# Second edge loop of a graph network: one of 64 gathered tiles moves from an indirect DMA to single-row DMAs of ScalarE

## What was changed

In each turn of the second loop GpSimd gathers 63 tiles and leaves out the last one, slot 63. ScalarE brings the 128 rows of that slot: it loads source numbers from SBUF into four registers at a time, and issues one DMA of one row (512 bytes) for each, its address taken from the register. It does 20 rows ahead of each of the turn's first six copies, 8 ahead of the seventh and none ahead of the eighth. The source numbers come as one row of 128 values by two DMAs of ScalarE per turn, from a new flat input `src_flat`. TensorE waits, ahead of a turn's last pair, for the rows of both kinds. A set of semaphores of an earlier stage is shared instead of doubled (`x_loaded` for `x_again`).

```diff
+LOADS = 4
+ACT_ROWS = (20, 20, 20, 20, 20, 20, 8, 0)
+def row_gather(eng, to, table, rows, at, n, top, landed):
+    for a in range(at, at + n, LOADS):
+        regs = [eng.alloc_register(f"row{next(NUMBERS)}") for _ in range(LOADS)]
+        eng.load(regs, rows[0:1, a:a + LOADS])
+        for m, r in enumerate(regs):
+            v = eng.snap(r, min_val=0, max_val=top)
+            eng.dma_start(to[a + m:a + m + 1, :], table[bass.ds(v, 1), :]).then_inc(landed, 16)
+        for r in regs:
+            eng.free_register(r)
...
+                act_rows = sb("act_rows", [1, P], i32)
+                act_half = sum(ACT_ROWS[:3])
+                ends_at = [16 * (sum(ACT_ROWS[2 * n:2 * n + 2])) for n in range(4)]
+                def landed_in(q):
+                    return 16 * (2 * GT - (q == PPL - 1))
...
@@ SyncE
-                                    sp.wait_ge(l1_gathered[n], 16 * 2 * GT * (i + 1))
-                                sp.nop(nofuse=True)
+                                    sp.wait_ge(l1_gathered[n], landed_in(n) * (i + 1))
+                                    sp.nop(nofuse=True)
...
@@ GpSimd
-                                for j in range(GT):
+                                for j in range(GT - (s == GPL - 1)):
                                     pool.indirect_dma_start(G[:, s, j, :], None, h2_tab,
...
@@ TensorE
-                            pe.wait_ge(l1_gathered[q], 16 * 2 * GT * (i + 1))
+                            pe.wait_ge(l1_gathered[q], landed_in(q) * (i + 1))
+                            if q == PPL - 1:
+                                for n in range(4):
+                                    pe.wait_ge(act_landed[n], ends_at[n] * (i + 1))
...
@@ ScalarE
+                        def srcs(i, h):
+                            a, b = ((0, act_half), (act_half, P))[h]
+                            act.dma_start(act_rows[0:1, a:b], row(src_flat)[:, bass.ds(i * (GPL * GE) + GPL * GE - P + a, b - a)]
+                                          ).then_inc(act_srcs[h], 16)
+                        srcs(0, 0)
+                        srcs(0, 1)
                         def step(i, q):
                             p = PPL * i + q
+                            last = isinstance(i, int) and i == L1I - 1
+                            if ACT_ROWS[q]:
+                                if q == 0 or q == 3:
+                                    act.wait_ge(act_srcs[q // 3], 16 * (i + 1))
+                                    act.nop(nofuse=True)
+                                row_gather(act, G[:, GPL - 1, GT - 1, :], h2_tab, act_rows, sum(ACT_ROWS[:q]), ACT_ROWS[q], NP - 1,
+                                           act_landed[q // 2])
+                                if q == 2 and not last:
+                                    srcs(i + 1, 0)
+                                if q == 6 and not last:
+                                    srcs(i + 1, 1)
                             act.wait_ge(pair_done, p + 1)
                             nc.scalar.activation(A[:, q // OCT, :, q % OCT, :].rearrange("p b (u w) -> p b u w", u=2),
...
```

More of the change, by code:

```diff
@@ L3 @@
 from contextlib import ExitStack
+from itertools import count
 P = 128
@@ L21 @@
 BEHIND = 11
+LOADS = 4
+NUMBERS = count()
+ACT_ROWS = (20, 20, 20, 20, 20, 20, 8, 0)
 def after(eng, sem, n):
@@ L27, in after, with gnn @@
         eng.wait_ge(sem, n)
+def row_gather(eng, to, table, rows, at, n, top, landed):
[7 more added lines that the diff above has]
+            eng.free_register(r)
 def there(k):
     return not (isinstance(k, int) and k < 0)
-def gnn(nc, x, dst, first, last, src_cols, dst_cols, next_cols, type_cols, w, W1, b1, W2, b2, U1, c1, U2, c2,
+def gnn(nc, x, dst, first, last, src_cols, src_flat, dst_cols, next_cols, type_cols, w, W1, b1, W2, b2, U1, c1, U2, c2,
         basis, comp_t, root, bias, out, n_real):
@@ L811, in rows @@
                 return xa[:, k * CH:(k + 1) * CH, :]
-            x_again = [sem(f"x_again{n}") for n in range(NCH)]
             wts_loaded = sem("wts_loaded")
@@ L837, in _ @@
                     for k in range(NCH):
-                        sp.dma_start(rows(k), x_rows[:, k * CH:(k + 1) * CH, :]).then_inc(x_again[k], 16)
+                        sp.dma_start(rows(k), x_rows[:, k * CH:(k + 1) * CH, :]).then_inc(x_loaded[k], 16)
                     for k in range(NCH):
@@ L847, in _ @@
                     for k in range(NCH):
-                        pool.wait_ge(x_again[k], 16)
+                        pool.wait_ge(x_loaded[k], 32)
                         nc.gpsimd.tensor_tensor(rows(k), rows(k), c2b[:, :].unsqueeze(1).to_broadcast([P, CH, D]), ALU.add).then_inc(x_offset, 1)
@@ L960, in gnn @@
         l1_added = sem("l1_added")
+        act_landed = [sem(f"act_landed{n}") for n in range(4)]
+        act_srcs = [sem(f"act_srcs{n}") for n in range(2)]
         sum_sems = [l1_consts, l1_iota, consts_kept, *kinds_loaded, *l1_idx_loaded, *l1_gathered, types_hot, coef_step, hot_ready, sel_ready, pair_done,
-                    sums_copied, l1_added]
+                    sums_copied, l1_added, *act_landed, *act_srcs]
         def sum_edges(tag):
@@ L996, in sum_edges @@
                 idxs = sb("idxs1", [P, GPL, GT], i32)
+                act_rows = sb("act_rows", [1, P], i32)
+                act_half = sum(ACT_ROWS[:3])
+                ends_at = [16 * (sum(ACT_ROWS[2 * n:2 * n + 2])) for n in range(4)]
+                assert sum(ACT_ROWS) == P
+                def landed_in(q):
+                    return 16 * (2 * GT - (q == PPL - 1))
                 psA = ps("psA1", [P, BANKS, 2 * NB * W])
@@ L1312, in _ @@
                     sp.wait_ge(out_stored, 16 * NCH)
-_INS = ['x', 'dst', 'first', 'last', 'src_cols', 'dst_cols', 'next_cols', 'type_cols', 'w', 'W1', 'b1', 'W2', 'b2', 'U1', 'c1',
+_INS = ['x', 'dst', 'first', 'last', 'src_cols', 'src_flat', 'dst_cols', 'next_cols', 'type_cols', 'w', 'W1', 'b1', 'W2', 'b2', 'U1', 'c1',
         'U2', 'c2', 'basis', 'comp_t', 'root', 'bias']
@@ L1341 @@
         'x': np.pad(x, ((0, n_pad - n), (0, 0))), 'dst': np.pad(dst_pad, (1, 0), constant_values=-1),
-        'first': dst_pad[::GE], 'last': dst_pad[GE - 1::GE], 'src_cols': columns(padded(src, 0)), 'dst_cols': columns(dst_pad),
+        'first': dst_pad[::GE], 'last': dst_pad[GE - 1::GE], 'src_cols': columns(padded(src, 0)), 'src_flat': padded(src, 0), 'dst_cols': columns(dst_pad),
         'next_cols': columns(np.pad(dst_pad, (0, 1), constant_values=-1)[1:]), 'type_cols': columns(padded(kind, 0)),
```

## What the kernel has to compute

```python
h = relu(layernorm(x))
x = x + L0(h, edge_weight, src, dst, ...)     # messages by a two-layer network, segment_max over dst
h = relu(layernorm(x))
W = (w_comp @ weight.reshape(B, I * O)).reshape(R, I, O)      # B = 4 bases, R = 8 edge types
msg = einsum('ni,rio->nro', h, W)[src, edge_type]
agg = segment_sum(msg, dst, num_segments=12500)
x = x + relu(h @ root_weight + agg + bias)
```

## The kernel as it stood

| what | value |
|---|---|
| measured time, median of 3 runs | 8190.63 us (8182.25 to 8192.45) |
| span of the profiled execution | 9683.0 us |
| TensorE busy | 6106.0 us (63%) |
| VectorE busy | 3925.0 us (41%) |
| ScalarE busy | 911.4 us (9%) |
| GpSimd busy | 6065.9 us (63%) |
| ScalarE by 40 slices of the span | 3111111111111111111131000000000000000001 |
| GpSimd by 40 slices of the span | 4666666666666666666646666666666666666664 |

### One profiled run, no edit

The page is one execution under the profiler, slowest core; times in us unless marked ns, Lnnn a source line. Parts: engine busy times, 40 slices in busy tenths (PEclk is TensorE's granted clock), DMA queues, the critical chain, the costliest instruction groups (busy, mean ns, idle before and its releaser), DMA issues. The chain is left out here.

```text
span 9683.0 us, 98708 instructions
## 1 busy us (share of the span) xinstructions
PE 6106.0 (63%) x23786; PEld 4063.2 (42%) x23786; DVE 3925.0 (41%) x6979; ACT 911.4 (9%) x1485; POOL 6065.9 (63%) x6297
## 2 busy tenths in 40 slices
PE   5777777777777777777774455555455555544555
PEld 4444544445444444544453333333333333333333
DVE  4444444444444444444452333333333333333333
ACT  3111111111111111111131000000000000000001
POOL 4666666666666666666646666666666666666664
PEclk7777777777777778777886666666667666766677
DMA  5222222222332233323231111111111111111112
GB/s 153 80 80 81 79 81 80 80 81 79 81 80 80 79 81 81 81 79 81 79 98 43 47 46 46 47 46 47 47 45 47 46 46 47 46 47 47 46 47 61
DMA packets 517379, 646.42 MB, mean 67 GB/s; under 512 B 213282, under 2 KB 340458, under 8 KB 516948
## 3 DMA queue, kind: packets, MB, share of 16 engines
q0 software_dynamic: 200704, 411.44, 16.6%
q1 hardware_dynamic: 303844, 227.85, 8.5%
q10 hardware_dynamic: 12768, 6.42, 0.2%
HBM read 617.04 MB, written 28.13 MB: 67 GB/s over the span
## 5 line engine op out<-in xcount | busy, mean ns | idle before, releaser
L554 POOL DMA_INDIRECT G<-p_tab,idxs x3136 | 3069.7, 979 | 1796.7 <-issue 876.1
L1064 POOL DMA_INDIRECT hT<-h_tab,idxs x3136 | 2966.3, 946 | 1575.1 <-issue 925.8
L1105 PE MATMUL psA<-S,hT 128*128 128x256 f32 x3136 | 1013.3, 460 | 1059.5 <-issue 1050.9
L1105 PE MATMUL psA<-hT 128*128 128x256 f32 x3136 | 958.5, 436 | 1093.6 <-issue 1088.0
L665 DVE TENSOR_TENSOR_SCAN R<-mk,R,psM 128x512 f32<-128x512 bf16 x784 | 998.5, 1274 | 1329.0 <-remote 693.1
L601 PE MATMUL psE<-E,O 128*128 128x64 f32 x6272 | 1014.9, 316 | 555.9 <-DVE E L676 402.5
L589 PE MATMUL psM<-Z,w 128*128 128x512 f32 x1568 | 1050.3, 758 | 427.7 <-ACT Z L642 379.5
L1105 PEld LDWEIGHTS psA<-S,hT 128*128 128x128 f32 x3136 | 729.2, 234 | 1346.2 <-issue 1240.9
L1105 PEld LDWEIGHTS psA<-hT 128*128 128x128 f32 x3136 | 679.6, 218 | 1376.9 <-issue 1299.2
L601 PEld LDWEIGHTS psE<-E,O 128*128 128x128 f32 x6272 | 959.9, 234 | 632.4 <-DVE E L676 455.1
L585 PE MATMUL psZ<-oh,Qw 65*128 65x512 f32 x1568 | 974.3, 706 | 33.1 <-issue 21.7
(11 more groups left out here) (87 smaller groups left out, 3256.5 us busy)
## 6 DMA issues: line engine op xcount, KB each, us to landing
mk<-marks SPq DMA_DIRECT2D x392, 256.0 KB
G<-p_tab,idxs POOLq DMA_INDIRECT x3136
pl<-marks SPq DMA_DIRECT2D x392, 128.0 KB
hT<-h_tab,idxs POOLq DMA_INDIRECT x3136
Qw<-q_tab SPq DMA_DIRECT2D x784, 32.0 KB
xa<-in_x SPq DMA_DIRECT2D x28, 448.0 KB, 6.7
p_tab<-pr SPq DMA_DIRECT2D x14, 448.0 KB, 3.2
idxs<-in_src_cols SPq DMA_DIRECT2D x392, 8.0 KB
```

Of the source, the lines that this page charges most:

```text
L554: pool.indirect_dma_start(G[:, r, j, :], None, p_tab, bass.IndirectOffsetOnAxis(ap=idxs[:, s, j:j + 1], axis=0)).then_inc(gathered[r], 16)
L1064: pool.indirect_dma_start(G[:, s, j, :], None, h2_tab, bass.IndirectOffsetOnAxis(ap=idxs[:, s, j:j + 1], axis=0)).then_inc(l1_gathered[q], 16)
L1105: ins = nc.tensor.matmul(psA[:, b, u * NB * W:(u + 1) * NB * W], G[:, 2 * q + u, j, :], S[q // 2 % 2][:, q % 2, u * GT + j, :, :].rearrang ...
```

## Forecast, written ahead of the run

GpSimd's gather issue was taken to bound both edge loops, 7840 us of 8190.63. Saving 61 us gave 8190.63 - 61 = 8130 us, with a little for the first turn and late rows 8133 us, between 8115 and 8480.

## On the chip

The edit cost 7.4% of the run time.

| kernel | measured time, median | ratio to before, 95% interval |
|---|---|---|
| before | 8190.63 us | |
| after | 8801.91 us (8793.19 to 8802.06) | 1.0743 (1.0726 to 1.0760) |

The change makes the kernel 611 us slower. The profiled execution of after took 8791.3 us, as long as the measured runs, so its waits can be read as waits of the measured time; that of before was 1492 us longer than its measured runs, and its stages aren't compared with those of after.

A forecast was written before the change was run, and what follows sets the result against it.

The forecast's parts named there:

- the gain that was forecast: Second loop: one gather of 64 leaves each of 49 turns, 49 x 1.25 = 61 us less, nearly all kept.
- GpSimd's issue was the pace, and a gather was worth 1.25 us: Both edge loops: GpSimd issuing gathers sets the time, 0.95 us each plus 0.30 us between, about 3920 us per loop.
- ScalarE's work, forecast as about 70 us of a turn: Second loop: issues, loads and copies take ScalarE 61 to 121 us, likelier about 70, just within a turn of 79.
- The term of 128 issues and 32 loads: ScalarE, each turn of the second loop: 42 to 88 us for 128 row DMAs, 14 to 28 us for register loads.
- The step that failed: End of each second-loop turn: rows land before the last pair, TensorE sees no new wait, nearly all 61 us stays.
- The rival that was named: Second loop: rows cost ScalarE 0.69 us, its turn is 107 us or more, adding 1320 us; slower had chance 0.37.

## Afterwards

### Why the prediction was wrong

The measured outcome, 1.0743 of the time before, has one main cause: in each of 49 turns ScalarE needs 92.2 us, where GpSimd needed 80 before and 79 after the change. Of these 92.2 us, 82.5 are its own work and 9.7 a wait for the last pair of the turn, behind which alone its next row can be issued, as the rows have a single slot. Both parts are shown by runs. With a spare slot that lets the rows be fetched a turn ahead, the time fell from 1.0743 to 1.0122 of before; with half as many register loads as well, to 0.9928; without any rows it is 0.9927. Of the 8.16% between the change and no rows (668 us of 8190.63), removing the slot's wait first gave back 6.21% (509 us), and ScalarE's work above GpSimd's pace was the other 1.95% (160 us). In another order the shares would be others, as no turn can fall under GpSimd's 79 us. With the spare slot and the longer loads together the moved gather brought 59 us (8120.91 against 8180.01 on the same chip), nearly the gain that was forecast.

- **GpSimd's issue was the pace, and a gather was worth 1.25 us: right.** The forecast took 0.95 us for a gather and 0.30 us to the next, and read the measured time by them, leaving out the further waits of a profiled execution that was 1492 us longer. Without rows the kernel took 8119.04 us against 8179.19 for the kernel before on the same chip, 60 us less, where 61 were forecast. The sum was sound: 2 x 3136 gathers at 1.25 us fill 7840 of 8190.63 us.

- **ScalarE's work, forecast as about 70 us of a turn: too small, it is 82.5.** The term of 128 issues and 32 loads was put at 65 us. The seven blocks of rows took 72.0, the start of the turn and the gaps around the copies 5.7, the copies themselves 4.8. A row's DMA has a record of 0.22 us in the median, less than the 0.33 to 0.69 us that the forecast went by, but the next one starts 0.39 us after it, and the first one behind each load has a record of 0.46 us. A load of four registers takes 586 ns, within the 0.4 to 0.9 us that were assumed. Together four rows and their load take 2.4 us. Not in the sum at all was the start of a turn: 3.6 us from the last copy to the first row. On the register load the Trainium skill ("DMA: Bandwidth & Descriptors", "Latency and other measured facts") gives about 600 ns as its floor, and says that the compiler unrolls by four to spread it. The trace has 586 ns for four registers and 776 ns for eight, so a longer load is cheaper by the register; but it also has 0.30 us for VectorE's loads of one register (line 1256), so 600 ns was no floor here.

- **The step that failed: "the rows of a turn land before its last pair, TensorE sees no new wait".** It compared ScalarE's work with the length of a turn, as if the turns of ScalarE could follow each other without a gap. They can't: the last pair of a turn starts 1.1 us after the last row was issued, it and the product with the bases behind it take 9.6 us, and only after the copy of that pair does ScalarE issue the next row. TensorE waited 34.9 us for the rows in front of that pair, and ScalarE 9.7 us for the pair. A turn of this engine is work plus that round trip, 82.5 + 9.7 = 92.2 us. About 2.5 of the 9.7 us are, by an estimate, TensorE's lower clock: after the idle 34.9 us the granted clock was 0.59 over this pair, and 1.00 where pairs followed each other. The diff shows the round trip: the rows go to slot 63, which the turn's last pair reads, and the block of rows stands behind the wait for that pair in ScalarE's program. Even at the 70 us that were forecast, I estimate a turn of 70 + 9.7 = 80 us, no faster than before.

- **The rival that was named, in which a row's issue costs 0.69 us and the kernel takes 9510 us: wrong in its price, right in its place.** A row cost about 0.6 us with its share of the load, where the rival had 0.69 us for the issue alone. ScalarE did become the pace of the loop, and with 112 rows a turn the time was 8296.18 us, 506 less: each row is worth 32 us while ScalarE sets the pace.

- **The gain vanished, it wasn't cancelled.** With GpSimd's 64th gather put back beside the rows, into a slot that nobody reads, the kernel took 8790.15 us, as long as with the change: GpSimd's wait in each turn fell from 13.8 to 12.6 us. Once another engine is the pace, the work taken off GpSimd counts for nothing.

Not tried were eight registers a load with the single slot. With the spare slot, 16 rows took 9.56 us from one copy to the next with four registers a load and 8.35 with eight, so a load saved was worth 0.6 us, and I estimate 92.2 - 16 x 0.6 = 82.6 us a turn, somewhat slower than the 80 us before. By the same sum neither the spare slot alone (82.0 us, measured) nor the longer loads alone reach the 79 us that GpSimd needs.

### What to carry to other kernels

Work that moves to an idle engine must fit into a turn together with every wait that its own buffers put between its turns: ask when the buffer that it fills becomes free, and add the way from its last write over the reader back to its first write. With one buffer, work and round trip add up; with two, only the work counts. An engine that issues DMAs and loads registers looks idle on the page, so its load is to be read from the pitch of the issues in its timeline, with loads, gaps and the start of the turn.

### What the runs showed of the hardware

- A DMA of one row with its address in a register cost ScalarE 0.22 us in the record (0.46 the first behind a load) and about 0.4 us from one to the next; four with their load 2.4 us (a quarter of the 9.56 us for 16 rows from one copy to the next), eight with theirs 4.2 us (half of the 8.35 us for 16).
- A load of one register took VectorE 0.30 us; four took ScalarE 586 ns and eight 776 ns.
- ScalarE's loop grew by 128 row DMAs and their loads, and the instruction queue carried 329 packets (2.70 MB) after the change and 41 (0.34 MB) in the kernel without rows: about 288 / 48 = 6 packets, 49 KB, in each turn but the first. The turn from 6448 to 6540 us has 6 of them. I read this as ScalarE's loop being fetched again in every turn. In the gap of 3.6 us between a turn's last copy and the next row (6447.8 to 6451.4 us) 3 of these packets moved. The Trainium skill ("Runtime: NRT & Kernel Launch", "Instruction fetch mechanics") says that a branch to code outside the fetched pages stalls until the target page is there. The packets agree, but no run took the gap away by itself, so that the fetch makes up the whole of it is argued, not shown.
- Gathers kept their pitch of 1.25 us beside 128 row DMAs a turn, in every kernel with rows.
- TensorE's granted clock was 0.50, the lower of its two levels, while it stood idle from 6500 to 6520 us, and 0.59 over the 6.1 us and 17 matmuls with which the last pair then ran; where pairs followed each other it was 1.00, with 34 matmuls in 7.0 us.
